# An fp32 feed-forward, causal masks inside the score product, and a reordered prologue in a transformer block on one core

### Which function is being tuned?

```python
y   = modulated_linear(x, cond)                 # per-sequence styles, demodulation, bias, clip
q, k, v = y @ Wq.T + bq, y @ Wk.T + bk, y @ Wv.T + bv
q, k = rope(q), rope(k)
att = softmax(where(tril, q @ k.T / sqrt(8), -inf))
x   = x + (att @ v) @ Wo.T + bo
U   = (cond @ W_dec + b_dec).reshape(B, 129, 30)  # a decoder makes a matrix per sequence
w   = U @ V
o   = x @ w[:, :-1] + w[:, -1:]
h   = gelu(o @ binarize(w1).T + b1)
x   = x + h @ binarize(w2).T + b2
```

### What does the change do?

The feed-forward's products take fp32 operands, so that the split of the decoder output and of the hidden values goes away. The scores' second pass uses the mask rows too, which are built anew as a tree that serves both directions, and GpSimd's masks go. Two heads share a 32-row output through shifted value columns, so that one PSUM bank holds the whole output of a batch; it is evicted, transposed and normalised once. In the prologue the third buffer's mask rows are set by VectorE rather than copied by DMA, PARTS has two buffers, the first load of x is halved, the table of the square root is loaded first, and the decoder products come earlier.

```diff
 # scores, second pass
-                        m = mm(out[:, i * L:(i + 1) * L], KS[s][0:KST, h, 0:P], QS[s][0:KST, h, :],
+                        mm(out[:, i * L:i * L + P], KS[s][:, h, 0:P], QS[s][:, h, 0:P], start=True, stop=True)
+                        m = mm(out[:, i * L + P:(i + 1) * L], KS[s][0:KST, h, 0:P], QS[s][0:KST, h, P:L],
                                start=True, stop=True)
...
-                        m = mm(out[:, i * P:(i + 1) * P], KS[s][0:KST, h, P:L], QS[s][0:KST, h, P:L],
+                        m = mm(out[:, i * P:(i + 1) * P], KS[s][:, h, P:L], QS[s][:, h, P:L],
 # value products
-                pe.wait_ge(mask_done, 6 * b + 3 * half + 3)
...
+            def values(b, t, half, g, j):
+                at = 64 * (4 * half + j) + (32 - D - 1) * g
+                return VA[b % 4][:, t, :, :].rearrange("p h c -> p (h c)")[:, at:at + 32]
+            def pv(b, half):
+                pe.wait_ge(exp_done, 12 * b + 6 * half + 6)
...
+                for g in range(2):
+                    for j in range(4):
+                        mm(POUT[32 * j:32 * j + 32, cols:cols + L], values(b, 0, half, g, j),
+                           PX[:, px + g, j * L:(j + 1) * L], start=(g == 0), stop=False, skip_group_check=True)
+                    for j in range(4):
+                        m = mm(POUT[32 * j:32 * j + 32, cols + P:cols + L], values(b, 1, half, g, j),
+                               PX[:, px + 2, (4 * g + j) * P:(4 * g + j + 1) * P], start=False, stop=(g == 1),
+                               skip_group_check=True)
 # the projection of batch s-1 in the rounds
-                    if tick == 3 and tail:
-                        pv(s - 1, 1, 0)
-                        pv(s - 1, 1, 1)
-                    if tick == 5 and tail:
-                        turn_out(s - 1, 0)
-                    if tick == 6 and tail:
-                        turn_out(s - 1, 1)
-                    if tick == 8 and tail:
-                        turn_heads(s - 1)
-                    if tick == 10 and tail:
-                        out_product(s - 1)
+                    if tick == 1 and tail:
+                        pv(s - 1, 1)
+                    if tick == 4 and tail:
+                        turn_out(s - 1)
+                    if tick == 6 and tail:
+                        turn_heads(s - 1)
+                    if tick == 8 and tail:
+                        out_product(s - 1)
 # feed-forward
-                for i in range(3):
-                    m = mm(PH[n][:, :], SG1[:, n * P:(n + 1) * P], O2P[:, p % 2, i, :], start=(i == 0),
-                           stop=(i == 2))
+                mm(PH[n][:, :], SG1F[:, n * P:(n + 1) * P], O2[:, p % 2, :], start=True, stop=True) \
+                    .then_inc(h_psum, 1)
...
-                for i in range(3):
-                    m = mm(PF[p % 2][:, :], SG2[:, n * P:(n + 1) * P], HP[p % 2][:, n, i, :],
-                           start=(n == 0 and i == 0), stop=(n == NF - 1 and i == 2))
+                m = mm(PF[p % 2][:, :], SG2F[:, n * P:(n + 1) * P], HS[p % 2][:, n, :],
+                       start=(n == 0), stop=(n == NF - 1))
...
-            split_o2(0)
             residual(B - 2)
...
-                for dst in (HS[:, n, :], HP[p % 2][:, n, 0, :])[:1 if p == LAST else 2]:
-                    nc.scalar.activation(dst, PH[n][:, :], ACT.Gelu, ...)
+                nc.scalar.activation(HS[p % 2][:, n, :], PH[n][:, :], ACT.Gelu, ...)
 # prologue: DMA queue
-            sp.dma_start(X[:, 0:2 * L], xT[:, 0:2 * L]).then_inc(in_x0, 16)
+            sp.dma_start(X[:, 0:L], xT[:, 0:L]).then_inc(in_x0, 16)
...
+            sp.dma_start(X[:, L:2 * L], xT[:, L:2 * L]).then_inc(in_x1, 16)
...
-            for S in (QS, KS):
-                sp.dma_start(S[2][MROW:, :, :], S[0][MROW:, :, :]).then_inc(rows_copied, 16)
 # prologue: ScalarE
+            load_root()
+            demodulation_root()
             modulate(0)
-            demodulation_root()
...
-                if b:
-                    act.wait_ge(scratch[(b - 1) % 2], 64 * ((b - 1) // 2 + 1))
+                if b >= 2:
+                    act.wait_ge(scratch[b % 2], 64 * (b // 2))
 # prologue: VectorE
             clip(1)
+            set_rows(1)
             rope_sine(1, 0)
...
             clip(2)
-            set_rows(1)
             rope_sine(2, 0)
             rope_sine(2, 1)
             rope_sum(2)
+            set_rows(2)
             for n in range(6):
                 reduce_max(0, n)
 # GpSimd
-                pool.affine_select(out=v, in_=v, compare_op=ALU.is_ge, fill=0.0, base=0,
-                                   pattern=[[0, n], [1, P]], channel_multiplier=-1).then_inc(mask_done, 1)
```

More of the change, by code:

```diff
@@ L49 @@
 MASK0 = 65
+MASK1 = MROW + 2
 V_BIAS, V_AFFB, V_BQ, V_BK, V_BV, V_BO, V_B2, V_B1 = 0, 1, 2, 3, 4, 5, 6, 7
@@ L72, in build @@
         ROPE = sb("ROPE", [P, 2, L])
-        ROWSB = sb("ROWSB", [P, 3, P], BF16)
-        ROWSQ, ROWSK, IDB = (ROWSB[:, i, :] for i in range(3))
+        ROWSB = sb("ROWSB", [P, 5, P], BF16)
+        ROWSQ, ROWSK = (ROWSB[:, 2 * i:2 * i + 2, :].rearrange("p t q -> p (t q)") for i in range(2))
+        IDB = ROWSB[:, 4, :]
         MATS = sb("MATS", [P, 2 * C])
@@ L85, in build @@
         DCO = sb("DCO", [P, B])
+        ROOT = sb("ROOT", [P, 2])
         UDEC = sb("UDEC", [2 * B, UC])
@@ L116, in build @@
         ABS = PX[:, 11, 0:F]
-        HS = PX[:, 3:5, :].rearrange("p m (n t) -> p (m n) t", n=2)
-        HP = [PX[:, m:m + 3, :].rearrange("p m t -> p (m t)").bitcast(BF16)
-              .rearrange("p (n i t) -> p n i t", n=NF, i=3) for m in (0, 7)]
+        HS = [PX[:, m:m + 2, :].rearrange("p m (n t) -> p (m n) t", n=2) for m in (3, 0)]
         O2 = PX[:, 5, :].rearrange("p (s t) -> p s t", s=2)
         OUT = PX[:, 6, :].rearrange("p (s t) -> p s t", s=2)
-        OT = sb("OT", [P, 4, L])
-        RL = sb("RL", [P, T, H])
+        OT = sb("OT", [P, 2, L])
+        RL = sb("RL", [P, T * H // 2, 2])
         ON = sb("ON", [P, T, C])
@@ L148, in build @@
         in_x0 = sem("in_x0")
+        in_x1 = sem("in_x1")
         in_x = sem("in_x")
@@ L270, in store_parts @@
                 for first in (0, 3):
-                    sp.dma_start(SCR[b % 2][:, first].rearrange("s p t -> p s t"), PARTS[:, 0, :, :]) \
+                    sp.dma_start(SCR[b % 2][:, first].rearrange("s p t -> p s t"), PARTS[:, b % 2, 0, :, :]) \
                         .then_inc(scratch[b % 2], 16)
@@ L455, in turn_out @@
[L455 to L461, removed]
+            def values(b, t, half, g, j):
[3 more added lines that the diff above has]
+                pe.wait_ge(exp_done, 12 * b + 6 * half + 6)
+                if half == 0:
+                    wait(pe, x1_ready, b)
+                    pe.wait_ge(v_ready, b + 1)
+                px, cols = 6 * (b % 2) + 3 * half, half * L
+                for g in range(2):
[6 more added lines that the diff above has]
+                               skip_group_check=True)
+                m.then_inc(o_psum, 1)
@@ L462, in turn_out @@
+            def turn_out(b):
+                pe.wait_ge(o_sb, b + 1)
+                for t in range(T):
+                    for half in range(2):
+                        at = t * L + half * P
+                        m = pe.transpose(POUT[:, at:at + P], OT[:, half, t * P:(t + 1) * P], ID[:, :])
                 m.then_inc(tr_psum, 1)
             def turn_heads(b):
-                pe.wait_ge(norm_done, 2 * b + 2)
+                pe.wait_ge(norm_done, b + 1)
                 for t in range(T):
@@ L495, in _ @@
             v_product(0)
+            decode(1)
             y_product(1)
-            decode(1)
+            decode(2)
             qk_product(1)
+            decode(3)
             v_product(1)
@@ L503, in _ @@
             v_product(2)
-            scores_for_max(0, 1)
-            decode(2)
-            for n in range(2, 8):
+            for n in range(1, 8):
                 scores_for_max(0, n)
-            decode(3)
             turn_max(0, 0)
@@ L621, in _ @@
             o2_product(2)
-            pv(B - 1, 1, 0)
+            pv(B - 1, 1)
             h_product(0, 2)
             h_product(0, 3)
+            turn_out(B - 1)
             h_product(1, 0)
-            pv(B - 1, 1, 1)
-            turn_out(B - 1, 0)
             h_product(1, 1)
+            turn_heads(B - 1)
+            f_product(0, 0)
+            f_product(0, 1)
+            out_product(B - 1)
             h_product(1, 2)
[L630 to L633, removed]
             h_product(1, 3)
-            out_product(B - 1)
             f_product(0, 2)
             f_product(0, 3)
-            h_product(2, 0)
             o2_product(3)
-            for n in range(1, 4):
+            for n in range(4):
                 h_product(2, n)
@@ L656, in modulate @@
                     act.wait_ge(prep, 1)
+                if b == 1:
+                    act.wait_ge(in_x1, 16)
                 if b == 2:
@@ L700, in exponent, with take_out @@
```

(130 more changed lines are left out.)

178 lines of the change are left out of this document (37 added, 141 removed).

### What does the profiler show before the change?

The page is one execution under the profiler, slowest core; times in us unless marked ns, Lnnn a source line. Parts: engine busy times, 40 slices in busy tenths (PEclk is TensorE's granted clock), DMA queues, the critical chain, the costliest instruction groups (busy, mean ns, idle before and its releaser), DMA issues.

```text
span 211.6 us, 4133 instructions
## 1 busy us (share of the span) xinstructions
PE 162.9 (77%) x1503; PEld 110.4 (52%) x1506; DVE 163.6 (77%) x261; ACT 120.9 (57%) x240; POOL 102.6 (48%) x108
## 2 busy tenths in 40 slices
PE   2383459697999599599599599859799797198793
PEld 1131235385667478487377477646677443153252
DVE  1284698976967997997986986994965967979973
ACT  2533415865558467566565657644647599489150
POOL 6030590515934672772782772371433329938800
PEclk9998555967679799889979969996999999889699
DMA  4999597055217127035134433600000000000022
GB/s 98 392 312 210 144 205 150 5 150 102 76 29 152 29 74 155 5 99 132 28 104 84 76 89 65 150 1 5 0 5 3 0 3 0 0 3 2 0 99 99
DMA packets 13379, 17.63 MB, mean 83 GB/s; under 512 B 1639, under 2 KB 11223, under 8 KB 12421
## 3 DMA queue, kind: packets, MB, share of 16 engines
q1 hardware_dynamic: 13359, 17.37, 32.7%
HBM read 10.56 MB, written 5.37 MB: 75 GB/s over the span
## 4 chain that ended last, share of the span: by engine, by line
PE 47%; DVE 28%; ACT 8%; DMA 7%; issue 4%; POOL 3%; SPq 1%; ACTq 0%; DVEq 0%
PE POUT L445 8%; DVE MX L984 6%; PE PSM L392 6%; PE PST L424 6%; DVE RS L969 5%; PE PSM L390 4%; POOL RC L864 3%; PE POUT L449 3%; PE PST L429 3%; ACT PX L811 3%; DMA parts<-PARTS 3%; DMA KS<-parts 2%; DMA X<-xT 2%; PE PIN L373 2%; DVE PX L1103 2%
## 5 line engine op out<-in xcount | busy, mean ns | idle before, releaser
L984 DVE TENSOR_REDUCE MX<-PSM 128x2 f32<-128x512 f32 (+1 forms) x96 | 61.9, 683 | 13.3 <-PE PSM L392 13.0
L887 POOL TENSOR_SCALAR_AFFINE_SELECT PX<-PX 128x512 f32<-128x512 f32 (+1 forms) x48 | 42.2, 888 | 50.9 <-ACT PX L698 50.9
L698 ACT ACTIVATE PX<-PST 128x512 f32<-128x512 f32 x96 | 52.3, 595 | 9.2 <-PE PST L429 4.9
L392 PE MATMUL PSM<-KS,QS 128*128 128x128 bf16 x256 | 38.6, 241 | 2.6 <-DMA KS<-parts 2.2
L390 PE MATMUL PSM<-KS,QS 65*128 65x128 bf16 x128 | 24.7, 246 | 12.0 <-DVE MX L984 12.0
L392 PEld LDWEIGHTS PSM<-KS,QS 128*128 128x128 bf16 x256 | 23.6, 108 | 7.5 <-DMA KS<-parts 2.9
L424 PE MATMUL PST<-QS,KS 65*128 65x256 bf16 x128 | 26.0, 289 | 0.5 <-DMA QS<-NM 0.5
L969 DVE TENSOR_TENSOR RS<-QK,ROPE 64x512 f32<-64x512 f32 x16 | 21.5, 1344 | 5.4 <-ACT QK L676 5.0
L445 PE MATMUL POUT<-PX,VA 128*32 128x256 f32 x256 | 22.3, 424 | 1.3 <-DVE X L1011 1.3
L390 PEld LDWEIGHTS PSM<-KS,QS 65*128 65x128 bf16 x128 | 14.0, 111 | 16.7 <-DVE MX L984 14.4
L864 POOL TENSOR_TENSOR RC<-QK,ROPE 128x512 f32<-128x512 f32 x8 | 12.1, 1512 | 21.4 <-ACT QK L676 21.4
(11 more groups left out here) (101 smaller groups left out, 312.1 us busy)
## 6 DMA issues: line engine op xcount, KB each, us to landing
parts<-PARTS SPq DMA_DIRECT2D x32, 128.0 KB, 2.0
KS<-parts SPq DMA_DIRECT2D x8, 256.0 KB
QS<-parts SPq DMA_DIRECT2D x8, 256.0 KB
QS<-parts SPq DMA_DIRECT2D x8, 128.0 KB
KS<-parts SPq DMA_DIRECT2D x8, 128.0 KB
PX<-wdec SPq DMA_DIRECT2D x1, 967.5 KB, 7.0
X<-xT SPq DMA_DIRECT2D x1, 768.0 KB, 9.4
outT<-PX SPq DMA_DIRECT2D x3, 256.0 KB, 2.4
```

Source lines behind the costliest of these rows:

```text
L392: m = mm(out[:, at:at + P], QS[s][:, h, q], KS[s][:, h, q], start=True, stop=True)
L698: nc.scalar.activation(PX[:, 6 * (b % 2) + u // 2, 512 * (u % 2):512 * (u % 2) + 512], PST[(12 * b + u) % 3][:, :], ACT.Exp, scale=float(D ...
L887: pool.affine_select(out=v, in_=v, compare_op=ALU.is_ge, fill=0.0, base=0, pattern=[[0, n], [1, P]], channel_multiplier=-1).then_inc(mask_ ...
L984: v.tensor_reduce(MX[:, b % 2, t, h0:h0 + nh], PSM[(12 * b + n) % 3][:, :].rearrange("p (h k) -> p h k", h=nh), AX.X, ALU.max) \
```

### How long did it take before?

| what | value |
|---|---|
| time, three executions | 214.08, 213.89, 211.50 us; median 213.89 us |
| profiled execution: its time, its span | 213.34 us, 211.6 us |
| busy over the span: TensorE / VectorE / ScalarE / GpSimd | 162.9 / 163.6 / 120.9 / 102.6 us |
| stretch 25 to 40 us: TensorE / VectorE busy, granted clock | 10.44 / 12.86 of 15 us, 0.60 |
| stretch 95 to 114 us: TensorE / VectorE / ScalarE / GpSimd busy, granted clock | 16.50 / 15.54 / 11.81 / 10.29 of 19 us, 0.91 |
| stretch 165 to 180 us: TensorE / VectorE / ScalarE / GpSimd busy, granted clock | 12.04 / 11.92 / 11.62 / 7.53 of 15 us, 1.00 |
| stretch 180 to 195 us: the same | 10.76 / 13.49 / 11.31 / 10.71 of 15 us, 0.89 |
| maxima on VectorE, 96 | 61.9 us, 683 ns each |
| exponentials on ScalarE, 96 | 52.3 us, 595 ns each |
| causal masks on GpSimd, 48 | 42.2 us, 888 ns each |
| bf16 hidden products, h (46 recorded) / f (35 recorded) | 13.9 / 9.2 us |

### Did it help?

The kernel now needs 7.6% less time.

The kernel after takes 197.22 us (median of four executions, 196.66 to 197.53), the kernel before 213.84 us (211.50 to 214.08, measured beside it). The ratio is 0.924 with a 95% interval of 0.917 to 0.931: faster by 7.6%. The profiled execution took 197.50 us with a span of 195.2 us.

What follows compares the result with a forecast made beforehand. It took VectorE and TensorE to wait for each other in turn in the rounds, and TensorE to bind the end. Gains of 7.7 (end), 6 (rounds) and 3 us (prologue) sum to 16.7, from 213.9 to 197 us, range 189 to 205.

Steps and rivals of the forecast that it cites:

- the end: From VectorE's split before the first hidden product to the last store: no splits, TensorE then binds; gain 7.7 us.
- the rounds: Seven rounds of 16.7 us: GpSimd's masks and half the evictions, head transposes and normalisations go; 0.9 us each, 6 us.
- the prologue: Before the rounds: a 1.28 us table load leaves the chain, the 5.42 us store loses its competitor; gain 3 us.
- a risk in the feed-forward: Fp32 feed-forward: granted clock falls to 0.60, its 30 us become 50, kernel about 217 us; slower given 0.02.
- The rearranged projection: In the rounds: half of the evictions, head transposes and normalisations go; counted within 0.9 us a round, without its own size.
- The first size: Before the first hidden product: without VectorE's split of the decoder output, about 3.7 us go from the chain.
- The step that failed: Last batch's residual queues behind VectorE's split, 163.28 to 167.06 us; about 3.7 us taken as leaving the chain.
- The price of a bf16 split: Feed-forward on TensorE: three bf16 passes about 0.85 us, against about 0.93 us for one fp32 product of 512 columns.
- an over-sized residual: Residual releasing the last batch's value products, behind the split on VectorE: about 3.7 us off the chain without it.

### Why was the prediction right in its sum and wrong in its terms?

The prediction said 197 us, and the kernel takes 197.22 us. It summed 7.7 us at the end (3.7 us ahead of the first hidden product and 4 us behind it), 6 us in the rounds and 3 us in the prologue. The spans of the profiled executions differ by 16.4 us: 10.1 us from the end of the prologue to the first hidden product (forecast 6 and 3.7), 6.4 us from there on (forecast 4), nothing in the prologue (forecast 3). That the sum came out is luck in part, as the errors cancelled.

- **The main cause** of the measured gain is that TensorE's one long wait in each round, 2.5 us for VectorE, is gone, and the fall of its clock to 0.50 behind that wait with it. Moving GpSimd's causal masks into the score products, with everything else as before, shortens the wait to 1.7 us, keeps the clock in two of three steady rounds, and brought the kernel from 212.9 to 201.0 us. The fp32 feed-forward alone brought it from 213.1 to 206.5 us. The product of their two ratios is 0.918, inside the interval of the whole change (0.917 to 0.931): no loss or gain of the rest is clear of the noise. Nor is the masks' share fixed: with GpSimd's masks put back into the kernel after, on a tile that nobody reads, it took 200.7 us, and its rounds kept the clock at 1.00 with no wait over 1.2 us. So what else the change does in the rounds keeps the long wait out too, and which part of it does was not isolated.
- **The rounds** were forecast to give 0.9 us each, from VectorE's operations that GpSimd's masks lengthen. Measured 1.27 us (16.76 to 15.49 us) in three of them, and of that 1.1 us is a mechanism the prediction left out: VectorE's lengthened work made TensorE wait 2.5 us at one place, and its clock then stood at 0.50. With the kernel before kept whole and only this gap filled by products that nobody reads, the clock stayed at 1.00, the round fell to 15.65 us, and the kernel took 206.1 us. With the fp32 feed-forward alone the clock held by itself in one round, and that round took 15.64 us. The lengthened operations are real as well: with the masks moved alone an undisturbed round is 14.5 us, 1.1 us under that; but the kernel after gives about as much back. The two intervals behind the steady rounds gave 2.6 and 2.3 us more. They are nearly as short (14.09 and 14.50 us) with the unread masks running, so the masks' load on VectorE is not what made them long. The prediction took the clock only as a risk in the feed-forward; it had in its own table a granted clock of 0.91 in the rounds.
- **The rearranged projection** (one bank, one eviction, one normalisation) was counted as a gain in the rounds. A round whose clock holds is 1.0 us longer with it: 15.49 us in the whole change against 14.5 us with the masks alone. The trace of the kernel after shows TensorE waiting 1.2 us a round for the one eviction, which ScalarE does behind a demodulation and an exponential; that this is the cause was not isolated.
- **The end** was forecast as 3.7 us ahead of the first hidden product and 4 us from there. The mechanism held: with the fp32 feed-forward alone the last stretch went from 41.95 to 37.95 us, forecast 38 us. The first size did not hold: that kernel took 1.6 us less from the last copy of a row of maxima to the first hidden product (11.09 to 9.46 us). The step that failed took how much later the residual ran on VectorE (3.7 us) for what TensorE lost. TensorE had other score products to do in that time; its own wait for the residual was 1.3 us in the trace of before. In the whole change the last stretch is 35.57 us, 2.4 us shorter again: with the fp32 feed-forward alone TensorE still waits twice 0.7 us there for the last batch's projection and is busy for 1.0 us more. That this comes from the rearranged projection is read from the rows and was not isolated. The price of a bf16 split was misread, too: three bf16 passes of 512 columns took 0.69 us at full clock (twelve in 2.75 us) and not 0.85 us, so the fp32 product, forecast at 0.93 us and measured at 0.90 us (four in 3.60 us), costs TensorE more, not about the same. The gain is what the splits no longer cost the other engines: VectorE was busy for 32.8 us of the last stretch before and for 9.7 us with the fp32 feed-forward alone.
- **The prologue** was forecast to give 3 us and gave 0.0 (39.35 and 39.39 us). Both gains happened and were lost to program order. The table load left the path, and the first product for query and key still started at 10.13 us (10.02 before), since ScalarE modulates the second batch ahead of demodulating the first and its x landed at 8.70 us. With these two exchanged it started at 8.42 us, and the prologue ended 0.8 us earlier. And the first score products came 2.6 us sooner (28.43 against 30.99 us), but VectorE first set the third buffer's mask rows, in two copies of 1.22 us from 32.55 us on, and took its first maximum at 34.83 us, against 33.22 us before. This second loss is read from the timelines; no run moved the copies. VectorE in the kernel after, then in the kernel before:

```profile
33.69 1.22 DVE L876 COPY KS<-ROWSB 128x4096 bf16<-128x4096 bf16 x1
34.83 3.67 DVE L906 TENSOR_REDUCE MX<-PSM 128x4 f32<-128x512 f32 x6
```

```profile
33.22 1.28 DVE L984 TENSOR_REDUCE MX<-PSM 128x4 f32<-128x512 f32 x2
```

So the forecast time is right because a mechanism that was missed (the clock, 1.1 us a round) and larger gains in the last rounds and in the last stretch made up for a prologue that gave nothing, a projection that lengthened the undisturbed round, and an over-sized residual.

### What carries over to other kernels?

Look in each period of a loop for the longest wait of TensorE, and at the granted clock in the us behind it: a wait of 2.5 us in a round was followed by the lower clock in most rounds, which cost another 1.1 us, and several short waits of the same sum cost no clock. Size the removal of a delay by the wait of the engine that bounds, not by how much later the delayed instruction ran. And when something gets ready earlier, check in program order what its next reader still has to do first.

### What did the runs show of the hardware?

- TensorE got faster by doing more: 2.3 us of products into unused columns in each of five rounds shortened the kernel before by 3.0% (0.960 to 0.979), with the granted clock going from 0.90 to 1.00 in the steady rounds. The fall is not certain: behind a wait of 2.5 us the clock stayed at 1.00 in one round of the kernel before with the fp32 feed-forward, and behind a wait of 1.7 us it fell in one round and not in the two before it, both without masks and with the masks moved alone.
- A VectorE operation on 128x16 elements, with both inputs in SBUF, took 0.17 us alone and 1.00 us (92.95 to 93.95 us) beside GpSimd's masks, which ran until 93.93 us; the maxima that VectorE reads from PSUM took 683 ns before and 682 ns after. The Trainium skill, "SBUF — State Buffer", section "SBUF: two separate sides", says that a VectorE instruction with two SBUF inputs and a GpSimd instruction that reads SBUF take a shared pair of ports by an exclusive lock, and that the one that comes second waits for the other's whole instruction; these rows agree.
- Four fp32 products of 512 columns took 3.60 us and twelve bf16 passes of 512 columns 2.75 us, both at full clock. So an exact three-part split of activations saved TensorE 0.2 us a product here, and it cost the other engines more: the feed-forward got 4 us shorter without it.
